# Attention rounds of eight key tiles in place of four, each max pair issued behind the score step of its own number

## Chip, cores and metric

One core of one Trainium2 chip runs the whole program in one launch. The time is the device time in microseconds (us) of that core; lower is better. Engines are named as in the profile: PE (TensorE matmuls), PEld (its weight loads), DVE (VectorE), ACT (ScalarE), POOL (GpSimd) and SP (SyncE, which only issues DMAs here); SPq and ACTq are DMA issues of those engines.

## The reference

Four layers of relative-position attention and a feed-forward block run on two batches of 1024 tokens (128 features, 16 heads of 64); the result is gated by a small mixture of experts, which runs first and is not touched.

```python
def layer_norm(x, g, b): ...
for i in range(L):                                   # L, H, D, DH = 4, 16, 128, 64
    qkv = h @ W_qkv[i]; q, k, val = split into heads
    kr = (r @ W_r[i]).reshape(s_len, H, DH)
    AC = jnp.einsum('bqhd,bkhd->bhqk', q + u, k)
    BD = jnp.einsum('bqhd,khd->bhqk', q + v, kr)
    prob = jax.nn.softmax((AC + BD) * inv_sqrt_d, axis=-1)
    vec = jnp.einsum('bhqk,bkhd->bqhd', prob, val).reshape(b, s_len, H * DH)
    h = layer_norm(h + vec @ W_o[i], ln1_g[i], ln1_b[i])
    ff = jax.nn.relu(h @ W_ff1[i] + b_ff1[i]) @ W_ff2[i] + b_ff2[i]
    h = layer_norm(ff, ln2_g[i], ln2_b[i])
x = x + s * silu(ffn(xn))
```

## The kernel before

Eight **stages** (4 layers x 2 batches) of eight **units** each (a pair of heads) make 64 units, n = 8s + p. A unit has 16 **score steps**: two halves of 512 queries times eight key tiles of 128 keys. One step is eight matmuls into two of the four PSUM banks of `sc` (four terms, two heads side by side in the array). ACT takes the exponential of both banks into `probs` (`exps`), and `weighted_values` multiplies it with V into the bank `pv`. A step may start when the exponential of the step two before has freed its banks.

The softmax subtracts a row maximum, so each unit also has 16 **max pairs** (`max_pair`): two matmuls, one a head, into two of the three banks of `mxp`, which DVE reduces (`max_reduce`, one custom instruction and one accumulator read a head). The second matmul of a pair waits for the first reduction of the pair before it. Max pairs run ahead of their unit by `FIRST_MAX` places. After the eighth pair of a half DVE writes `m_hi`, and SP moves it into `q_row` with eight DMAs (`max_rows`); the first step of a half needs it in its fourth term.

The order of all work is written out by hand, engine by engine, in **rounds**. In a round before: one max pair, two steps, then pair, step, pair, step, pair; then `weighted_values` of the four steps; then **chunks**: other matmuls that borrow the four `sc` banks, and whose evacuation the next steps wait for (`freed`). Chunks are the projections of the next unit (`proj`; ACT rounds the result in `hi_half`, DVE subtracts in `lo_half`), the sums of the exponentials (`sum`), the output projection of the unit before (`op`; DVE adds it in `add_projected`), layer norm (`lc`, `lw`) and feed-forward (`f1`, `f2`), both out of the table `POST`, and the values of the next stage (`v`, out of `VALUES`; ACT copies them to `st_val` and stores them). `NORM` says in which round the elementwise steps of layer norm stand on ACT and POOL.

The exponentials are summed over key tiles elementwise: POOL adds all of head 1 and half of head 0 (`first_sums`, `more_sums`), DVE the other half of head 0 (`head0_sums`, after its pairs and ahead of the chunks of the round). POOL also normalises (`normalise`) and splits weights (`split_w`).

A plain unit is one without `POST` and `VALUES` chunks. Ahead of the units a prologue computes 16 values chunks of stage 0 and the first `FIRST_MAX` pairs; behind them stands a tail (`TAIL`).

Of the kernel before, what the change touches and what calls it, by code (L numbers as in the profile page):

```python
# [7 lines left out]
PAIRS = HEADS // 2  # L8
# [10 lines left out]
FIRST_MAX = 11  # L19

POST = {(1, 0): [("lc", 0)], (1, 1): [("lw", 0), ("lc", 1)], (1, 2): [("lw", 1)], (2, 1): [("f1", 0), ("f1", 1)],
        (2, 2): [("f1", 2), ("f1", 3)], (2, 3): [("f1", 4), ("f1", 5)], (3, 0): [("f1", 6)], (3, 1): [("f1", 7), ("f2", 0)],
        (3, 2): [("f2", 1), ("lc", 2)], (3, 3): [("lw", 2), ("lc", 3)], (4, 0): [("lw", 3)]}
VALUES = {(5, 2): (0, 2), (5, 3): (2, 4), (6, 0): (4, 5), (6, 1): (5, 7), (6, 2): (7, 9), (6, 3): (9, 11), (7, 0): (11, 12),
          (7, 1): (12, 14), (7, 2): (14, 16)}


NORM = {"square": [5, 6, 15, 16], "root": [6, 7, 16, 17], "check": [7, 8, 17, 18], "scale": [8, 8, 19, 20],
        "correct": [8, 9, 18, 19], "rescale": [9, 10, 20, 20], "finish": [9, 10, 20, 20]}

SPLIT_V = [(2, 3), (3, 0), (3, 1), (3, 2)]
# [4 lines left out]
def build(nc, a, out_t):  # L36
# [9 lines left out]
    with ctx:  # L46
# [23 lines left out]
        zeros = sb("zeros", [128, HALF])  # L70
# [5 lines left out]
        probs = sb("probs", [128, 4, 2, HALF])  # L76
# [14 lines left out]
        junk = sb("junk", [128, 3, HALF])  # L91
# [55 lines left out]

        du, c_w, c_r = spare[0], (c_all[:, 0, :], c_all[:, 1, :]), spare[1]
# [8 lines left out]
        st_x, st_g = st_val[:, 0, :], st_val[:, 1, :]  # L157
# [63 lines left out]
        def pairs_of(n, r):  # L221

            at = [4 * r + i + FIRST_MAX for i in range(4)]
            return [(n + t // 16, t % 16) for t in at if n + t // 16 < UNITS]

        def chunks_of(n, r):

            s, p = n // PAIRS, n % PAIRS
            extra = []
            if s:  # L230
                H = 4 + 4 * (s - 1)
                for kind, i in POST.get((p, r), []):
                    extra.append((kind, {"lc": H + i - 4, "lw": H + i - 4, "f1": 8 * (s - 1) + i, "f2": 2 * (s - 1) + i}[kind]))
            if s < LAST and (p, r) in VALUES:
                extra += [("v", 16 * (s + 1) + i) for i in range(*VALUES[p, r])]
            out = []
            if n + 1 < UNITS:
                out += [("proj", 4 * (n + 1) + o) for o in ((0, 1), (2,), (3,), ())[r]]
            if r == 0 and n:
                out.append(("sum", n - 1))  # L240
            if r == 2 and n + 1 == UNITS:
                out.append(("last", 0))
            if r == 3 and n:
                out += [("op", 2 * n - 2), ("op", 2 * n - 1)]
            if r == 3 and n + 1 == UNITS:
                out.append(("op", 2 * n))
            out += extra
            return [(4 - len(out) + i, *use) for i, use in enumerate(out)]
# [19 lines left out]
        TAIL = [(0, "last", 1), (M2, "t", H_END), (2, "op", 2 * UNITS - 1), (3, "t", H_END + 1),  # L268
# [8 lines left out]
        def _(sp):  # L277
# [75 lines left out]
            def load_v(m, part):  # L353
                s, p = m // PAIRS, m % PAIRS
                ts = slice(4 * part, 4 * part + 4)
                need(sp, pv_done, 4 * (m - 1))
                for i in range(2):
                    sp.wait_ge(v_out[i], 64 * s + 32 * (part + 1))
# [62 lines left out]
            for n in range(UNITS):  # L421
# [8 lines left out]

                if n:
                    spread_sums(n - 1)
                if more:
                    load_c(n + 1, 1)
                max_rows(n, 1)
                if n:
                    spread_reciprocals(n - 1)

                if more:
                    load_v(n + 1, 0)  # L440

                    max_rows(n + 1, 0)
# [7 lines left out]
                if s == LAST and p == 0:  # L450
                    sp.wait_ge(g_out, 16 * BATCH)
                    for i in range(2):
                        sp.wait_ge(v_out[i], 64 * STAGES)
# [8 lines left out]
        def _(pe):  # L462
# [130 lines left out]
            def weighted_values(n, r):  # L593
                half, s = r // 2, n % 2
                if r % 2 == 0:
                    need(pe, pv_ev, 2 * n + half)
                if r < 2:
                    pe.wait_ge(v_in[s][r], 16 * (n // 2 + 1))
                for i in range(4):
                    step = 4 * r + i  # L600
                    kt = step % 8
                    pe.wait_ge(exp_done, 16 * n + step + 1)
                    for h in range(2):
                        last = nc.tensor.matmul(pv[64 * h:64 * h + 64, :], v_slot[:, s, kt, 64 * h:64 * h + 64],  # L604
                                                probs[:, i, h, :], start=(kt == 0), stop=(kt == 7))
# [102 lines left out]
            chunks = []  # L708
            for n in range(UNITS):
                for r in range(4):  # L710
                    pairs = pairs_of(n, r)
                    if pairs:
                        max_pair(*pairs[0])
                    for i in range(4):
# [647 lines left out]
```

## Time and profile before

| what | us |
|---|---|
| median of three runs (3357.46 to 3358.94) | 3358.9 |
| the profiled execution, own time | 3357.85 |
| its span, first to last instruction | 3356.1 |
| PE busy in the span | 3243.7 (97%) |
| DVE / POOL / ACT busy | 2545.3 / 2276.9 / 1758.6 |
| mean granted TensorE clock | 0.995 |

The span leaves 1.75 us of the execution's own time outside. Busy PE time counts modelled, overlapping matmul ends, so a share of 97% does not say that nothing is lost: losses are read from the distance between the starts of matmuls.

### The profile page before, as it was taken

How to read it: one execution, taken by the hardware profiler on the slowest of the kernel's cores; microseconds unless marked ns; L12 is line 12 of the kernel's file. 1: busy time of each engine (PE TensorE's matmuls, PEld its weight loads, DVE VectorE, ACT ScalarE, POOL GpSimd, SP SyncE). 2: the span in 40 equal slices, each digit the busy share in tenths (PEclk: the TensorE clock that was granted, in tenths of full speed). 3: DMA queues.
4: the chain of work that ended last, by engine and by line, in shares of the span. 5: the costliest groups of instructions: out<-in, count | busy, mean ns of one | idle time of the engine just before them, and what ended most of it. 6: DMA issues, size and time to landing. Idle time of an engine off the chain costs nothing.

```text
span 3356.1 us, 53379 instructions
## 1 busy us (share of the span) xinstructions
PE 3243.7 (97%) x17904; PEld 1816.7 (54%) x17904; DVE 2545.3 (76%) x5573; ACT 1758.6 (52%) x2230; POOL 2276.9 (68%) x1681
## 2 busy tenths in 40 slices
PE   5999999999999999999999999999999999999997
PEld 4675555555555555555555555555555555555553
DVE  6887887776877767776777768777777767777785
ACT  4784444455554555455554554555544555555543
POOL 3225776677767767777767767677767767677773
PEclk9999999999999999999999999999999999999998
DMA  2223222221232112221222222321122212322120
GB/s 92 83 68 110 57 57 70 82 62 41 51 94 64 46 45 82 79 57 45 57 85 69 50 51 66 88 61 47 47 82 76 50 47 69 87 64 57 41 64 17
DMA packets 334238, 214.76 MB, mean 64 GB/s; under 512 B 178500, under 2 KB 278980, under 8 KB 332932
## 3 DMA queue, kind: packets, MB, share of 16 engines
q1 hardware_dynamic: 324460, 176.73, 20.9%
q10 hardware_dynamic: 9504, 34.61, 2.6%
q8 instruction: 144, 2.36, 0.3%
q14 instruction: 130, 1.06, 0.1%
HBM read 173.16 MB, written 37.02 MB: 63 GB/s over the span
## 4 chain that ended last, share of the span: by engine, by line
PE 82%; ACT 8%; DVE 5%; issue 2%; POOL 1%; DMA 0%; SPq 0%; ACTq 0%; POOLq 0%; DVEq 0%
PE pv L604 26%; PE sc L590 24%; PE mxp L574 8%; PE sc L551 8%; ACT probs L901 5%; PE sc L629 4%; PE sc L636 2%; PE sc L612 2%; PE sc L643 2%; PE sc L562 1%; PE sc L563 1%; PE sc L564 1%; PE sc L666 1%; PE sc L661 1%; DVE k_lo L1064 1%
## 5 line engine op out<-in xcount | busy, mean ns | idle before, releaser
L1246 POOL TENSOR_TENSOR acc<-acc,probs 128x512 f32<-128x512 f32 x1024 | 1440.0, 1412 | 491.4 <-ACT probs L901 387.2
L1094 DVE CUSTOM_DVE_ANT_0 junk<-mxp,c_all 128x512 f32<-128x512 f32 x2048 | 1328.0, 688 | 336.2 <-PE mxp L574 328.8
L901 ACT ACTIVATE probs<-sc 128x1024 f32<-128x1024 f32 x1024 | 1029.1, 1026 | 430.1 <-PE sc L590 346.5
L604 PE MATMUL pv<-probs,v_slot 128*64 128x512 f32 x4096 | 935.4, 598 | 0.0
L1123 DVE TENSOR_TENSOR acc<-acc,probs 128x512 f32<-128x512 f32 x512 | 700.5, 1368 | 64.0 <-POOL acc L1239 25.8
L1239 POOL TENSOR_TENSOR acc<-probs 128x512 f32<-128x512 f32 x256 | 324.4, 1289 | 330.3 <-ACT probs L901 330.3
L604 PEld LDWEIGHTS pv<-probs,v_slot 128*64 128x64 f32 x4096 | 271.3, 136 | 502.0 <-issue 488.5
L574 PE MATMUL mxp<-k_hi,q_hi 64*128 64x512 f32 x2048 | 486.0, 433 | 1.3 <-issue 1.3
L590 PE MATMUL sc<-q_hi,k_hi 64*128 64x512 f32 x2048 | 444.2, 421 | 37.9 <-DVE k_lo L1081 15.8
L590 PE MATMUL sc<-q_row,k_row 64*128 64x512 f32 x2048 | 412.9, 390 | 0.3 <-DMA q_row<-m_hi 0.3
L590 PE MATMUL sc<-q_hi,k_lo 64*128 64x512 f32 x2048 | 412.0, 391 | 0.0
L590 PE MATMUL sc<-q_lo,k_hi 64*128 64x512 f32 x2048 | 411.8, 390 | 0.0
L574 PEld LDWEIGHTS mxp<-k_hi,q_hi 64*128 64x128 f32 x2048 | 251.3, 184 | 216.8 <-issue 153.4
L852 ACT ACTIVATE q_hi<-sc,u_cols 128x512 fp32r<-128x512 f32 x128 | 88.2, 689 | 411.2 <-PE sc L551 411.2
L590 PEld LDWEIGHTS sc<-q_hi,k_hi 64*128 64x128 f32 x2048 | 195.1, 184 | 173.7 <-ACT probs L901 103.2
L867 ACT ACTIVATE vec<-pv 128x512 f32<-128x512 f32 x128 | 76.6, 599 | 364.5 <-PE pv L604 364.5
L590 PEld LDWEIGHTS sc<-q_row,k_row 64*128 64x128 f32 x2048 | 201.3, 185 | 40.4 <-DMA q_row<-m_hi 0.7
L590 PEld LDWEIGHTS sc<-q_lo,k_hi 64*128 64x128 f32 x2048 | 200.8, 185 | 40.1
L590 PEld LDWEIGHTS sc<-q_hi,k_lo 64*128 64x128 f32 x2048 | 200.8, 185 | 26.8
L1081 DVE TENSOR_TENSOR k_lo<-sc,k_hi 128x512 fp32r<-128x512 f32 x128 | 88.2, 690 | 156.9 <-ACT k_hi L849 156.9
L1270 POOL TENSOR_TENSOR vec<-vec,rb 128x512 f32<-128x512 f32 x126 | 186.4, 1502 | 0.0
L1094 DVE DVE_READ_ACCUMULATOR2_ANT mx<- 128x1 f32 x2048 | 170.6, 83 | 0.0
(201 smaller groups left out, 3333.2 us busy)
## 6 DMA issues: line engine op xcount, KB each, us to landing
c_all<-c_scratch SPq DMA_DIRECT2D x128, 512.0 KB, 4.3
v_scratch<-st_val ACTq DMA_DIRECT2D x64, 512.0 KB, 2.7
v_slot<-v_scratch SPq DMA_DIRECT2D x128, 256.0 KB, 3.4
rb<-reciprocal_scratch SPq DMA_DIRECT2D x126, 256.0 KB, 4.1
q_row<-m_hi SPq DMA_DIRECT2D x1024, 0.5 KB, 2.0
w_raw<-in_W_qkv SPq DMA_DIRECT2D x64, 128.0 KB, 2.8
hid<-route_scratch SPq DMA_DIRECT2D x8, 1024.0 KB, 6.7
w_raw<-in_W_r SPq DMA_DIRECT2D x64, 64.0 KB, 2.7
```

The lines of the kernel that those rows point to most:

```text
L551: last = nc.tensor.matmul(dst, wt[:, k, :], x, start=(j == 0), stop=(j == len(ops) - 1))
L574: last = nc.tensor.matmul(mxp[:, (at + h) % 3, :], q_hi[hs, s, half * HALF + j * 128:half * HALF + (j + 1) * 128], k_hi[hs, s, c * HALF:(c ...
L590: last = nc.tensor.matmul(sc[:, r + h, :], key[hs, s, ks], query[hs, s, qs], start=(j == 0), stop=(j == 3))
L604: last = nc.tensor.matmul(pv[64 * h:64 * h + 64, :], v_slot[:, s, kt, 64 * h:64 * h + 64], probs[:, i, h, :], start=(kt == 0), stop=(kt == 7))
L629: nc.tensor.matmul(dst, w_o[:, p, :], vec[:, n % 2, half * HALF:(half + 1) * HALF], start=True, stop=True).then_inc(op_mm, 1)
L852: nc.scalar.activation(q_hi[:, m % 2, cs], src, ACT.Identity, bias=u_cols[:, p:p + 1]).then_inc(hi_done, 1)
L901: nc.scalar.activation(probs[:, step % 4, :, :], sc[:, r:r + 2, :], ACT.Exp, scale=SCALE).then_inc(exp_done, 1)
L1094: nc.vector.tensor_tensor_reduce(junk[:, (at + h) % 3, :], mxp[:, (at + h) % 3, :], c_all[:, h, c * HALF:(c + 1) * HALF], -1.0, 3.0e38, AL ...
L1123: nc.vector.tensor_tensor(acc[:, n % 2, half, 0, :], acc[:, n % 2, half, 0, :], probs[:, i, 0, :], ALU.add).then_inc(add_done[half][0], 1)
L1239: nc.gpsimd.tensor_tensor(acc[:, n % 2, half, h, :], probs[:, 0, h, :], probs[:, 1, h, :], ALU.add).then_inc(add_done[half][h], 1)
L1246: nc.gpsimd.tensor_tensor(acc[:, n % 2, half, h, :], acc[:, n % 2, half, h, :], probs[:, i, h, :], ALU.add).then_inc(add_done[half][h], 1)
L1270: nc.gpsimd.tensor_tensor(v, v, rb[:, half, :], ALU.mult).then_inc(norm_done, 1)
```

## The change

Rounds hold eight steps (two rounds a unit). Each step is followed by the pair of its number, and no pair stands in front of the first step. `probs` has eight buffers. Chunks of two old rounds stand in one list, with tables `POST`, `VALUES` and `NORM` written anew; a list longer than four wraps around the banks, and a chunk then waits for the one that had its bank. `FIRST_MAX` falls from 11 to 8. To make room in SBUF, `max_reduce` writes its output over its own input in PSUM instead of into `junk`; `st_val` holds one half of the values a slot, stored in twice as many DMAs of half the size; `zeros` is one column, broadcast; `xtok` and the final inputs reuse other buffers. SP's `max_rows` of a unit's second half now stands behind both `load_c`. POOL does two additions of head 0 a half ahead of head 1, and DVE four in a row. In the last unit the normalisation of its first half moves behind the last steps.

```diff
-FIRST_MAX = 11
+FIRST_MAX = 8
...
+NORM = {"root": [3, 3, 7, 9], "check": [3, 3, 7, 9], "scale": [3, 3, 7, 9],
...
-        junk = sb("junk", [128, 3, HALF])
...
-            at = [4 * r + i + FIRST_MAX for i in range(4)]
+            at = [8 * r + i + FIRST_MAX for i in range(8)]
...
+            if r == 1 and n:
+                mid[0].append(("op", 2 * n - 2))
+                mid[2].append(("op", 2 * n - 1))
+            if r == 1 and n + 1 == UNITS:
+                mid[1].append(("last", 0))
+            out = more[0] + mid[0] + more[1] + mid[1] + more[2] + mid[2] + more[3]
...
-                for r in range(4):
+                for r in range(2):
                     pairs = pairs_of(n, r)
-                    if pairs:
-                        max_pair(*pairs[0])
-                    for i in range(4):
-                        for where, kind, k in chunks:
-                            if i < 2 and where in (2 * i, 2 * i + 1):
-                                pe.wait_ge(*freed(kind, k))
-                        scores(n, 4 * r + i)
-                        if 0 < i < len(pairs):
+                    for i in range(8):
+                        for where in (2 * i, 2 * i + 1):
+                            if where in held:
+                                pe.wait_ge(*freed(*held.pop(where)))
+                        scores(n, 8 * r + i)
+                        if pairs:
                             max_pair(*pairs[i])
                     weighted_values(n, r)
...
-                if c == 0:
-                    need(act, v_out[t % 2], 16 * (4 * s + t // 2))
-                nc.scalar.activation(st_val[:, t % 2, c * HALF:(c + 1) * HALF], src, ACT.Copy).then_inc(v_ev, 1)
...
+                need(act, v_out[c], 16 * (8 * s + t))
+                nc.scalar.activation(st_val[:, c, :], src, ACT.Copy).then_inc(v_ev, 1)
+                act.wait_ge(v_ev, i + 1)
+                act.dma_start(v_dram[s % 2, t, :, c * HALF:(c + 1) * HALF], st_val[:, c, :]).then_inc(v_out[c], 16)
...
-                    nc.vector.tensor_tensor_reduce(junk[:, (at + h) % 3, :], mxp[:, (at + h) % 3, :], c_all[:, h, c * HALF:(c + 1) * HALF],
+                    nc.vector.tensor_tensor_reduce(mxp[:, (at + h) % 3, :], mxp[:, (at + h) % 3, :], c_all[:, h, c * HALF:(c + 1) * HALF],
...
-                for i in (2, 3):
-                    step = 4 * r + i
+                for i in range(2 if (n, half) == (UNITS - 1, 1) else 4, 8):
+                    step = 8 * half + i
```

**PE, end of a plain unit.** Before, its last round ends with one max pair (L574), four key tiles of weighted values (L604) and two output projections (L629); the next round opens with a pair and two steps (four rows of L590 each).

```order
L574 MATMUL mxp<-k_hi,q_hi 128x512 x2
L604 MATMUL pv<-probs,v_slot 64x512 x8
L629 MATMUL sc<-vec,w_o 128x512 x2
L574 MATMUL mxp<-k_hi,q_hi 128x512 x2
L590 MATMUL sc<-q_hi,k_hi 128x512 x2
```

Now, with the lines three or so further down, eight key tiles stand together and the last projection of the next unit (L554) stands between the two output projections.

```order
L577 MATMUL mxp<-k_hi,q_hi 128x512 x2
L606 MATMUL pv<-probs,v_slot 64x512 x16
L631 MATMUL sc<-vec,w_o 128x512
L554 MATMUL sc<-h_hi,w_hi 128x512
L554 MATMUL sc<-h_lo,w_hi 128x512
L554 MATMUL sc<-h_hi,w_lo 128x512
L631 MATMUL sc<-vec,w_o 128x512
L595 MATMUL sc<-q_hi,k_hi 128x512 x2
L595 MATMUL sc<-q_hi,k_lo 128x512 x2
L595 MATMUL sc<-q_lo,k_hi 128x512 x2
L595 MATMUL sc<-q_row,k_row 128x512 x2
L577 MATMUL mxp<-k_hi,q_hi 128x512 x2
```

The pair in front of the first step is gone, and each step is followed by a pair.

**DVE, the same place.** Before: the last reductions (L1094, the custom instruction and its accumulator read), two additions to the sums of head 0, two output projections added, then reductions again.

```order
L1094 ISA junk,mx<-mxp,c_all 128x512
L1094 ISA mx 128x1
L1123 TENSOR_TENSOR acc<-acc,probs 128x512 x2
L1131 TENSOR_TENSOR hT<-sc,hT 128x512 x2
L1094 ISA junk,mx<-mxp,c_all 128x512
```

Now `m_hi`, four additions, and the `lo_half` of the projection between the two that are added:

```order
L1092 ISA mxp,mx<-mxp,c_all 128x512
L1092 ISA mx 128x1
L1098 TENSOR_REDUCE m_hi<-mx 128x8
L1120 TENSOR_TENSOR acc<-acc,probs 128x512 x4
L1128 TENSOR_TENSOR hT<-sc,hT 128x512
L1082 SCALAR_TENSOR_TENSOR q_lo<-sc,u_cols,q_hi 128x512
L1128 TENSOR_TENSOR hT<-sc,hT 128x512
L1092 ISA mxp,mx<-mxp,c_all 128x512
```

The reductions of the round behind start after one more addition pair than before, and write to `mxp`.

**ACT, the values of stage 0 in the prologue.** Before, two copies and one store:

```order
L859 ACTIVATE st_val<-pv 128x512
L859 ACTIVATE st_val<-sc 128x512
L862 DMA v_scratch<-st_val 128x1024
L859 ACTIVATE st_val<-sc 128x512 x2
L862 DMA v_scratch<-st_val 128x1024
```

Now a store behind each copy:

```order
L859 ACTIVATE st_val<-pv 128x512
L861 DMA v_scratch<-st_val 128x512
L859 ACTIVATE st_val<-sc 128x512
L861 DMA v_scratch<-st_val 128x512
L859 ACTIVATE st_val<-sc 128x512
```

The third copy overwrites the slot of the first, which was stored one copy earlier.

## Rows read from the trace of the kernel before

**Rows 1.** The page, busy time: us (share of the span) xinstructions.
```profile
PE 3243.7 (97%) x17904; PEld 1816.7 (54%) x17904; DVE 2545.3 (76%) x5573; ACT 1758.6 (52%) x2230; POOL 2276.9 (68%) x1681
```
**Rows 2.** Timeline of PE, one round: start us, us, what [idle before <-releaser].
```profile
1520.38 0.50 PE L574 MATMUL mxp<-k_hi,q_hi 64*128 64x512 f32 x2
1520.72 0.39 PE L590 MATMUL sc<-q_hi,k_hi 64*128 64x512 f32 x2
...
1522.55 0.39 PE L574 MATMUL mxp<-k_hi,q_hi 64*128 64x512 f32 x2
1523.01 0.50 PE L590 MATMUL sc<-q_hi,k_hi 64*128 64x512 f32 x2
...
1525.18 0.55 PE L574 MATMUL mxp<-k_hi,q_hi 64*128 64x512 f32 x2
1525.66 3.65 PE L604 MATMUL pv<-probs,v_slot 128*64 128x512 f32 x16
1529.24 0.50 PE L551 MATMUL sc<-h_hi,w_hi 128*128 128x512 f32 x1
```
**Rows 3.** The chain that ended last, in the same round: start us, us, what.
```profile
1521.93 1.03 ACT probs L901
```
**Rows 4.** Timeline of PE: the first round and the last weighted values of the units.
```profile
280.77 0.50 PE L574 MATMUL mxp<-k_hi,q_hi 64*128 64x512 f32 x2 [1.34 <-issue]
...
3302.84 1.51 PE L604 MATMUL pv<-probs,v_slot 128*64 128x512 f32 x6
```
**Rows 5.** Timeline of PE: the longest wait of a layer-norm round.
```profile
1670.71 0.49 PE L590 MATMUL sc<-q_hi,k_hi 64*128 64x512 f32 x2 [1.29 <-DVE k_lo L1081]
```
**Rows 6.** Timeline of DVE, a late round of a plain unit.
```profile
403.10 0.69 DVE L1094 CUSTOM_DVE_ANT_0 junk<-mxp,c_all 128x512 f32<-128x512 f32 x1
403.72 0.08 DVE L1094 DVE_READ_ACCUMULATOR2_ANT mx<- 128x1 f32 x1
...
404.38 0.69 DVE L1094 CUSTOM_DVE_ANT_0 junk<-mxp,c_all 128x512 f32<-128x512 f32 x1
```
**Rows 7.** Timeline of PE in the same round.
```profile
403.76 0.58 PE L574 MATMUL mxp<-k_hi,q_hi 64*128 64x512 f32 x2
404.27 1.94 PE L604 MATMUL pv<-probs,v_slot 128*64 128x512 f32 x8
```
**Rows 8.** Timeline of PE, the first projection behind weighted values.
```profile
1504.13 0.51 PE L551 MATMUL sc<-h_hi,w_hi 128*128 128x512 f32 x1
1504.48 0.39 PE L551 MATMUL sc<-h_lo,w_hi 128*128 128x512 f32 x1
1504.71 0.40 PE L551 MATMUL sc<-h_hi,w_lo 128*128 128x512 f32 x1
```
**Rows 9.** Groups by line: xcount | busy us, mean ns of one | idle before.
```profile
L1246 POOL TENSOR_TENSOR acc<-acc,probs 128x512 f32<-128x512 f32 x1024 | 1440.0, 1412 | 491.4 <-ACT probs L901 387.2 <-POOL acc L1246 2.6
L1123 DVE TENSOR_TENSOR acc<-acc,probs 128x512 f32<-128x512 f32 x512 | 700.5, 1368 | 64.0 <-POOL acc L1239 25.8 <-ACT probs L901 7.7 <-POOL acc L1246 2.5
...
L1131 DVE TENSOR_TENSOR hT<-sc,hT 128x512 f32<-128x512 f32 x128 | 88.6, 692 | 61.7 <-PE sc L629 61.0
```
**Rows 10.** Timeline of SP's queue, one half's maxima.
```profile
1509.74 5.00 SPq L367 DMA_DIRECT2D q_row<-m_hi  x8
```
**Rows 11.** The page, DMA issues: KB each, median us from issue to landing.
```profile
q_row<-m_hi SPq DMA_DIRECT2D x1024, 0.5 KB, 2.0
```
**Rows 12.** Timeline of ACT in the prologue, first store and last copies.
```profile
263.04 0.33 ACTq L862 DMA_DIRECT2D v_scratch<-st_val  x1
...
279.58 1.08 ACT L859 ACTIVATE st_val<-sc 128x512 f32<-128x512 f32 x2 [0.92 <-DMA v_scratch<-st_val]
```
**Rows 13.** Line 862, the stores of values.
```profile
DMA to landing us min/median/max: 2.6/2.7/5.4
```
**Rows 14.** Timeline of DVE, the reciprocal of the last unit's first half.
```profile
3294.90 3.36 DVE L1112 RECIPROCAL rb<-sc 128x512 f32<-128x512 f32 x1 [1.24 <-POOL vec L1270]
```
**Rows 15.** Groups by line, ACT: operands in PSUM (sc) and in SBUF (hid).
```profile
L859 ACT ACTIVATE st_val<-sc 128x512 f32<-128x512 f32 x124 | 74.1, 599 | 53.1 <-PE sc L564 47.6 <-DMA v_scratch<-st_val 0.9
...
L780 ACT ACTIVATE hid<-hid 128x512 f32<-128x512 f32 x28 | 17.7, 631 | 0.9
```
**Rows 16.** Timeline of DVE, a subtraction from SBUF to SBUF (experts).
```profile
89.86 0.69 DVE L1064 TENSOR_TENSOR q_lo<-acc,q_hi 128x512 fp32r<-128x512 f32 x1 [0.91 <-ACT q_hi L833]
```

More of the change, by code:

```diff
@@ L228, in chunks_of @@
             s, p = n // PAIRS, n % PAIRS
-            extra = []
+            more = [[], [], [], []]
             if s:
                 H = 4 + 4 * (s - 1)
-                for kind, i in POST.get((p, r), []):
-                    extra.append((kind, {"lc": H + i - 4, "lw": H + i - 4, "f1": 8 * (s - 1) + i, "f2": 2 * (s - 1) + i}[kind]))
+                for at, uses in enumerate(POST.get((p, r), [])):
+                    for kind, i in uses:
+                        more[at].append((kind, {"lc": H + i - 4, "lw": H + i - 4, "f1": 8 * (s - 1) + i, "f2": 2 * (s - 1) + i}[kind]))
             if s < LAST and (p, r) in VALUES:
-                extra += [("v", 16 * (s + 1) + i) for i in range(*VALUES[p, r])]
-            out = []
-            if n + 1 < UNITS:
-                out += [("proj", 4 * (n + 1) + o) for o in ((0, 1), (2,), (3,), ())[r]]
+                first = 16 * (s + 1) + sum(sum(VALUES[k]) for k in VALUES if k < (p, r))
+                front, behind = VALUES[p, r]
+                more[0] += [("v", first + i) for i in range(front)]
+                more[3] += [("v", first + front + i) for i in range(behind)]
+            mid = [[], [], []]
+            if n + 1 < UNITS:
+                for at, o in (((0, 0), (1, 1), (2, 2)), ((1, 3),))[r]:
+                    mid[at].append(("proj", 4 * (n + 1) + o))
+            if r == 1 and n:
[4 more added lines that the diff above has]
+            out = more[0] + mid[0] + more[1] + mid[1] + more[2] + mid[2] + more[3]
             if r == 0 and n:
                 out.append(("sum", n - 1))
[L241 to L248, printed above, removed]
+            return [((4 - len(out) + i) % 4, *use) for i, use in enumerate(out)]
         def freed(kind, i):
@@ L591, in scores, with weighted_values @@
                 last.then_inc(st_done, 1)
[L593 to L598, printed above, removed]
-                for i in range(4):
-                    step = 4 * r + i
-                    kt = step % 8
-                    pe.wait_ge(exp_done, 16 * n + step + 1)
+            def weighted_values(n, half):
+                s = n % 2
+                need(pe, pv_ev, 2 * n + half)
+                for kt in range(8):
+                    if half == 0 and kt % 4 == 0:
+                        pe.wait_ge(v_in[s][kt // 4], 16 * (n // 2 + 1))
+                    pe.wait_ge(exp_done, 16 * n + 8 * half + kt + 1)
                     for h in range(2):
                         last = nc.tensor.matmul(pv[64 * h:64 * h + 64, :], v_slot[:, s, kt, 64 * h:64 * h + 64],
-                                                probs[:, i, h, :], start=(kt == 0), stop=(kt == 7))
+                                                probs[:, kt, h, :], start=(kt == 0), stop=(kt == 7))
                 last.then_inc(pv_done, 1)
@@ L1155, in _ @@
                 s, p = n // PAIRS, n % PAIRS
-                for r in range(4):
+                for r in range(2):
                     pairs = pairs_of(n, r)
-                    for m, t in pairs[:2]:
+                    for m, t in pairs[:4]:
                         max_reduce(m, t)
@@ L1161, in _ @@
                         reciprocals(n - 1)
-                    for m, t in pairs[2:]:
+                    for m, t in pairs[4:]:
                         max_reduce(m, t)
                     head0_sums(n, r)
-                    if 0 < s < LAST and (p, r) == (5, 1):
+                    if 0 < s < LAST and (p, r) == (5, 0):
                         h_low(s + 1)
@@ L1232, in _, with first_sums @@
                     split_w(0)
-            def first_sums(n, r, h):
-                half = r // 2
-                for i in range(2):
-                    pool.wait_ge(exp_done, 16 * n + 4 * r + i + 1)
+            def first_sums(n, half, h):
+                pool.wait_ge(exp_done, 16 * n + 8 * half + 2)
                 need(pool, sum_mm, n - 1)
@@ L1240, in first_sums, with more_sums @@
                                         ALU.add).then_inc(add_done[half][h], 1)
-            def more_sums(n, r, h, i):
-                half, step = r // 2, 4 * r + i
+            def more_sums(n, half, h, i):
+                step = 8 * half + i
                 pool.wait_ge(exp_done, 16 * n + step + 1)
```

133 lines of the change are left out of this document (64 added, 69 removed).

## The prediction

> **What bounds the kernel now.** I read the page first, then the timeline of PE over a few units, then the chain of waits, then DVE, ACT, POOL and SP at the same places. PE is busy 97% of the span and DVE 76% [rows 1], so the time is PE's, and what is left to win lies in the spacing of its matmuls. A round shows it [rows 2]. Pair 0 starts at 1520.38, step 0 at 1520.72, pair 1 at 1522.55, step 2 at 1523.01, pair 3 at 1525.18, the weighted values at 1525.66: 5.28 us from the first start to the weighted values. Steps 0 and 1 take 1.83 us together, 0.915 each, and a pair that nobody delays takes 0.23 (below). Four of each are 4.58; the other 0.70 are losses. Step 2 comes 0.46 behind pair 1 instead of 0.23 and restarts slowly, since it waits for the exponential of step 0, which runs 1.03 us from 1521.93 [rows 3]; entering and leaving the round costs the rest. I read all 256 rounds in this way, from 280.77 to the last weighted values at 3302.84 [rows 4]: together 1389 us, of which 195 rounds stand near 5.28, 42 near 5.57 and 19 at 6.6 on average. The long ones wait for the evacuation of a chunk, up to 1.29 us in the rounds in which ACT does layer norm ahead of it [rows 5].
>
> **Inside the new rounds.** A step and a pair are 0.915 + 0.23 = 1.145 us of PE. DVE is slower. In a round in which it was late, the first reductions of two pairs start 1.28 apart (403.10 and 404.38) [rows 6], though the two reductions occupy it for 0.62 each (403.10 to 403.72), 1.24. The reason is a loop: the accumulator read ends at 403.80, only then may the second matmul of the next pair go; the pair and its 0.58 end at 404.34 [rows 7], and DVE starts 0.04 later. So from the second pair on a step costs 1.285, not 1.145. That is also more than half of the 2.29 from step 0 to step 2 (1520.72 to 1523.01), so the wait for exponentials goes and a wait for DVE takes its place.
>
> A round of eight, counted from the start of step 0: step 0 with a slow first matmul (0.34 for 0.23, as at 1520.38 to 1520.72) 1.02; pair 0's 0.39 and the 0.04 to DVE give its first reduction at 1.45; the eighth begins at 1.45 + 7 x 1.285 = 10.45; the weighted values begin 0.11 before it (404.27 against 404.38), at 10.34. Two old rounds are 10.56 at best. 127 rounds of 10.34 and the last, which has no pairs and goes by exponentials (about 2.4 per two steps, 9.4), make 1323 in place of 1389: **-66 us**.
>
> **Joints.** Each unit has two blocks of weighted values and chunks fewer. A block's entry costs 0.12 (1504.13 to 1504.48 against 0.23 from 1504.48 to 1504.71) [rows 8], and I take the same or a little less for its exit. That is 0.4 a unit, less one switch of the kind of matmul that the order op, proj, op adds: 0.3 on 63 units, **-19 us**.
>
> **Boundaries, now without a pair as cover.** Behind the last pair DVE works about 1.6 more (0.11, two reductions at 0.62, `m_hi`), then four additions at 1.37 [rows 9] until about 7.1 behind the start of the weighted values. These take 2 x 3.58 - 0.08 = 7.08 (1525.66 to 1529.24 for four), and a chunk 0.7 to 1.4 more, so the first `op_add` or `lo_half` isn't late. At the end of a unit the projection ends 0.96 before the block does; ACT's `hi_half` and DVE's `lo_half` and `op_add` (about 0.69 each, as the addition in [rows 9]) end some 1.3 behind the block, and step 1 wants that bank at 1.25 (step 0 and pair 0). I charge 0.25 with the slow restart, on the 30 units where no other chunk stands behind: **+7.5**. In (p, r) = (5, 0) the two operations of `h_low` stand between the additions and `lo_half`, at 0.69 to 1.37 each; the block's 11.8 cover all but about 1 of it, in six stages: **+6**; the layer-norm waits of old have their elementwise work under the weighted values now, and are in the -66. In the last stage four final operations (at 0.69 to 1.37, some 4 in all) stand ahead of the evacuation of the chunks, as before: **+4** again.
>
> POOL does ten additions a half and two normalisations a unit, at 1.41 [rows 9]: behind the first two exponentials (about 3.5 into the round) it needs 17 us in the second half of a unit, until 20.3, where the round is 10.34 + 7.08 + 2.8 = 20.2. With `split_w` (2.0) it is ready at 2.3 of the next round and wanted at 3.5: 1.2 to spare. SP moves maxima in 5.0 us and 2.0 to land [rows 10, 11]; behind `m_hi` at 1.7 that is 8.7, and the fourth term of the first step wants them at 7.08 + 2.8 + 1.0 = 10.9. In the other half they stand behind one more `load_c` issue (0.4) and have the longer chunk list. Both hidden, by 2 us.
>
> **Prologue and tail.** The copies of the values ran from about 261.9 (two copies ahead of the first store at 263.04) to 280.66, 18.8 us [rows 12]. Now a slot of `st_val` must be stored before each reuse: a copy of 0.60, its issue, and a landing of 2.6 [rows 13], less if half the bytes land sooner, make 2.9 to 3.3 for two values chunks. Seven of these and the last two copies (1.6) end at 283.8 to 286.6: 3 to 6 later, and a pair less in front: **+4.4**. In the tail the reciprocal of 3.36 [rows 14] ran beside the last steps, which it held up; now it stands alone ahead of the second: **+4** (the held-up steps are in the -66).
>
> **The output in PSUM.** No DVE instruction of this trace writes PSUM. The nearest rows are reads. DVE takes 692 ns with one operand in PSUM [rows 9] and 0.69 us with both in SBUF [rows 16]: no difference. ACT takes 599 from PSUM and 631 from SBUF [rows 15]: 32 less. So the price of a reduction changes by d between -0.032 and +0.032; I take 0, since DVE's own row is the nearer. With d the loop becomes the larger of 1.285 + d and 1.24 + 2d, 7 times in 127 rounds: 28 us either way at the ends. `zeros` broadcast on POOL keeps its element count; I price it at nothing, with POOL's 1.2 us as cover.
>
> The Trainium skill (Perfetto Trace Analysis, Optimizing Scalar/DVE Operations) gives DVE a fixed access overhead of about 60 ns on SBUF and 125 on PSUM. The trace does not show that for reads (692 ns and 0.69 us), and no run here shows it for writes; by its difference the estimate would be d = 0.065, a loop of 1.37, +76 us, and about 3375.
>
> **The sum** is made against the profiled execution's 3357.85, 1.75 outside its span and 1.05 below the median: 3357.85 - 66 - 19 + 7.5 + 6 + 4 + 4.4 + 4 = **3299 us**.
>
> **Rivals.** *DVE's writes are dearer (slower).* Reading and writing the same bank makes the reduction longer; DVE paces seven of eight steps, so each 0.01 of d costs 10 to 18 us. From d = 0.06 nothing is left of the gain; at 0.10 the loop is 1.44 and the time 3299 + 889 x 0.155 = 3437 (889 is 7 x 127). Against it: reads show no difference. Chance 0.13. The rule of the Trainium skill (Perfetto Trace Analysis, Optimizing Scalar/DVE Operations) lies on this side. *The boundaries take it back (no change).* If POOL's 1.2 us or DVE's order runs out, each round loses about 0.45 us at its first steps: 128 x 0.45 = 58, 3358. For it: DVE's chain at the end of a unit is late already, and additions of DVE and POOL stretch each other. Against it: the lists that have chunks behind give 1 to 4 us of cover. Chance 0.07. *A small price* (d near 0.03 or 0.2 a round at boundaries): 3318 to 3350, chance 0.15. *DVE's writes are cheaper:* no SBUF write any more; d = -0.03 gives 3271, and if the handshake overlaps as well, steps near 1.2 give about 3230. Chance 0.15. *The forecast*, 3280 to 3318: 0.50.
>
> Less than 0.2% (7 us) cannot be told from no change. Faster 0.80, same 0.07, slower 0.13. The range goes from 3258 to 3352, past both ends of d with the boundary costs; outside lie the slower case and half of no change, and a few in 100 below.
>
> **What would show it.** In the trace after: starts of reductions 1.28 to 1.29 apart inside a round; a reduction still near 0.69 us; 10.3 from the first step to the weighted values and 7.08 from there to the chunks; no wait of ACT's `probs` or PE's steps for exponentials; step 1 after a plain unit waiting 0.2 for `op_add`; the first step at about 285. Wrong would be: a longer reduction, a wait of step 0 in every round, or maxima landing late.

## The result, and the profile after

| what | us |
|---|---|
| before, median of six runs (3353.64 to 3358.94) | 3357.14 |
| changed, median of six runs (3339.14 to 3349.36) | 3341.39 |
| forecast | 3299 |
| profiled execution of the changed kernel, its span | 3339.14, 3337.2 |

The ratio is 0.9957, 95% interval 0.9945 to 0.9969: the change gains 0.43%, where 1.75% was forecast. The direction was right and the size was not.

I set the 128 new rounds against the 256 old ones, as the prediction did, each measured from its first step or pair to its weighted values, from there to its chunks, and from there to the next round:

| us | before | after | difference | forecast |
|---|---|---|---|---|
| first step or pair | 280.8 | 280.2 | -0.6 | +4.4 |
| inner rounds, sum | 1389.3 | 1411.1 | +21.8 | -66 + 7.5 + 6 + 4 |
| weighted values, sum | 917.4 | 898.2 | -19.2 | |
| chunks, sum | 718.9 | 693.4 | -25.5 | -19 with the values |
| behind the last weighted values | 49.7 | 54.2 | +4.5 | +4 |

The inner rounds came out 70 us dearer than forecast and the joints 26 cheaper. One round shows both. PE's timeline of a plain unit, which answers to [rows 2] (start us, us, what):

```profile
366.04 0.50 PE L595 MATMUL sc<-q_hi,k_hi 64*128 64x512 f32 x2
...
367.07 0.40 PE L577 MATMUL mxp<-k_hi,q_hi 64*128 64x512 f32 x2
367.46 0.50 PE L595 MATMUL sc<-q_hi,k_hi 64*128 64x512 f32 x2
...
374.82 0.80 PE L577 MATMUL mxp<-k_hi,q_hi 64*128 64x512 f32 x2
...
376.16 0.81 PE L577 MATMUL mxp<-k_hi,q_hi 64*128 64x512 f32 x2
376.89 7.09 PE L606 MATMUL pv<-probs,v_slot 128*64 128x512 f32 x32
383.91 0.50 PE L554 MATMUL sc<-h_hi,w_hi 128*128 128x512 f32 x1
...
406.61 1.13 PE L631 MATMUL sc<-vec,w_o 128*128 128x512 f32 x2
...
409.22 0.50 PE L595 MATMUL sc<-q_hi,k_hi 64*128 64x512 f32 x2
```

From 366.04 to 376.89 are 10.85 us, forecast 10.34. Neighbouring pairs stand 1.34 apart, forecast 1.285. The weighted values take 7.02, forecast 7.08, and the chunks at the end of the unit 2.61. The groups by line show what grew on DVE (xcount | busy us, mean ns of one | idle before):

```profile
L1092 DVE CUSTOM_DVE_ANT_0 mxp<-mxp,c_all 128x512 f32<-128x512 f32 x2048 | 1378.3, 716 | 234.3 <-PE mxp L577 231.9
...
L1092 DVE DVE_READ_ACCUMULATOR2_ANT mx<- 128x1 f32 x2048 | 290.1, 142 | 0.0
```

The same line of the kernel before (durations in ns: min/median/max), and who waited for it:

```profile
L1094 DVE CUSTOM_DVE_ANT_0 junk<-mxp,c_all x2048: 660/687/694, 263.1 to 3278.4; 128x512 f32<-128x512 f32 x187
L1094 DVE DVE_READ_ACCUMULATOR2_ANT mx<- x2048: 74/84/86, 263.7 to 3279.1; 128x1 f32 x187
...
  PEld mxp L574: 13.3, 60
```

In the mean the custom instruction grew by 4% (688 to 716 ns) and the accumulator read behind it from 0.083 to 0.142 us, each of 2048 times. The waits of the changed kernel (total us, times, longest) show who pays, 255.7 us where it was 13.3:

```profile
PEld mxp L577 <- DVE mx L1092: 255.7, 773, 0.5
```

DVE's timeline in a steady stretch, which answers to [rows 6]:

```profile
413.45 0.70 DVE L1092 CUSTOM_DVE_ANT_0 mxp<-mxp,c_all 128x512 f32<-128x512 f32 x1
414.07 0.14 DVE L1092 DVE_READ_ACCUMULATOR2_ANT mx<- 128x1 f32 x1
414.07 0.73 DVE L1092 CUSTOM_DVE_ANT_0 mxp<-mxp,c_all 128x512 f32<-128x512 f32 x1
414.72 0.14 DVE L1092 DVE_READ_ACCUMULATOR2_ANT mx<- 128x1 f32 x1
414.80 0.70 DVE L1092 CUSTOM_DVE_ANT_0 mxp<-mxp,c_all 128x512 f32<-128x512 f32 x1
```

The second reduction still starts 0.62 behind the first. But the first read now ends 0.76 behind the start (413.45 to 414.21), not 0.70 as in [rows 6], and only then may the second matmul of the next pair go. With the 0.54 from there to the end of the pair and the 0.04 to DVE that makes 1.34 or 1.35, and 771 neighbouring pairs stand between 1.34 and 1.36 apart.

**Rounds that stand out.** Three rounds at p = 6, in stages 2, 4 and 6, take 14.07, 14.30 and 12.89 us, where the one in stage 0 takes 10.88. PE's timeline of the first of them, ahead of it the first step of all (in brackets the idle time before, and what ended it):

```profile
280.16 0.80 PE L595 MATMUL sc<-q_hi,k_hi 64*128 64x512 f32 x2 [6.31 <-issue]
...
1302.77 0.79 PE L595 MATMUL sc<-q_hi,k_hi 64*128 64x512 f32 x2 [1.93 <-ACT st_val L859]
1303.33 0.66 PE L595 MATMUL sc<-q_hi,k_lo 64*128 64x512 f32 x2
1303.75 0.66 PE L595 MATMUL sc<-q_lo,k_hi 64*128 64x512 f32 x2
```

Step 1 waits for a copy of values, and ACT's timeline says that this copy waited for the store that held its slot:

```profile
1302.07 0.60 ACT L859 ACTIVATE st_val<-sc 128x512 f32<-128x512 f32 x1 [1.53 <-DMA v_scratch<-st_val]
```

Stores land in 2.0 us in the median, those four (1290 to 1306) in 3.4, with the feed-forward weights on the way at the same time:

```profile
v_scratch<-st_val ACTq DMA_DIRECT2D x4, 256.0 KB, 3.4
...
w_f<-in_W_ff SPq DMA_DIRECT2D x2, 256.0 KB, 4.9
```

The wait costs more than its 1.93 us: behind it the matmuls stand 0.42 apart instead of 0.23. The table by stretches (us, busy times, PEclk, DMA share, GB/s) has the granted clock at half there, 1.2 GHz, and again in the first round, where PE had been without work for 6.31 us before 280.16:

```profile
1302.50:1306.00 3.50, 3.23 (x16) 2.80 (x18) 0.70 (x3) 2.21 (x3) 0.00 (x0) 0.51 0.21 79
280.00:285.40 5.40, 5.24 (x24) 4.49 (x26) 1.98 (x5) 2.08 (x3) 0.00 (x0) 0.50 0.44 139
```

The first round of all took 12.78. Over the three long rounds the clock was 0.88, 0.88 and 1.00: the third had such a wait without the fall, and is the shortest.

### The profile page after: what moved, and what is told of

Read it like the earlier page. It is cut to its first block, busy times and chain, and to the rows that moved or that the text cites. A ratio compares the mean times of both kernels' runs of the same rounds, so it can differ in the third digit from the quotient of the medians.

```text
span 3337.2 us, 53485 instructions
## 1 busy us (share of the span) xinstructions
PE 3241.7 (97%) x17904; PEld 1819.7 (55%) x17904; DVE 2686.4 (80%) x5575; ACT 1780.1 (53%) x2230; POOL 2269.1 (68%) x1679
## 4 chain that ended last, share of the span: by engine, by line
PE 85%; DVE 8%; ACT 3%; DMA 2%; issue 2%; POOL 1%; ACTq 0%; SPq 0%; DVEq 0%; POOLq 0%
PE sc L595 26%; PE pv L606 25%; PE mxp L577 11%; PE sc L554 7%; PE sc L631 3%; DVE mxp L1092 2%; DVE acc L1120 2%; PE sc L638 2%; PE sc L645 2%; PE sc L614 2%; DMA v_scratch<-st_val 2%; PE sc L668 1%; PE sc L663 1%; PE sc L565 1%; ACT st_val L859 1%
## 5 line engine op out<-in xcount | busy, mean ns | idle before, releaser
L1092 DVE CUSTOM_DVE_ANT_0 mxp<-mxp,c_all 128x512 f32<-128x512 f32 x2048 | 1378.3, 716 | 234.3 <-PE mxp L577 231.9
L577 PE MATMUL mxp<-k_hi,q_hi 64*128 64x512 f32 x2048 | 717.3, 434 | 1.7
L595 PE MATMUL sc<-q_hi,k_hi 64*128 64x512 f32 x2048 | 639.1, 446 | 25.8 <-issue 6.3
L595 PE MATMUL sc<-q_hi,k_lo 64*128 64x512 f32 x2048 | 553.4, 393 | 0.0
L595 PE MATMUL sc<-q_lo,k_hi 64*128 64x512 f32 x2048 | 552.1, 392 | 0.0
L595 PE MATMUL sc<-q_row,k_row 64*128 64x512 f32 x2048 | 550.4, 391 | 0.0
L577 PEld LDWEIGHTS mxp<-k_hi,q_hi 64*128 64x128 f32 x2048 | 346.0, 184 | 277.2 <-DVE mx L1092 255.7
L595 PEld LDWEIGHTS sc<-q_row,k_row 64*128 64x128 f32 x2048 | 314.5, 185 | 36.8
L595 PEld LDWEIGHTS sc<-q_lo,k_hi 64*128 64x128 f32 x2048 | 314.4, 185 | 36.2
L595 PEld LDWEIGHTS sc<-q_hi,k_lo 64*128 64x128 f32 x2048 | 315.9, 186 | 28.2
L1092 DVE DVE_READ_ACCUMULATOR2_ANT mx<- 128x1 f32 x2048 | 290.1, 142 | 0.0
```

The source lines that it names most:

```text
L577: last = nc.tensor.matmul(mxp[:, (at + h) % 3, :], q_hi[hs, s, half * HALF + j * 128:half * HALF + (j + 1) * 128], k_hi[hs, s, c * HALF:(c ...
L595: last = nc.tensor.matmul(sc[:, r + h, :], key[hs, s, ks], query[hs, s, qs], start=(j == 0), stop=(j == 3))
L1092: nc.vector.tensor_tensor_reduce(mxp[:, (at + h) % 3, :], mxp[:, (at + h) % 3, :], c_all[:, h, c * HALF:(c + 1) * HALF], -1.0, 3.0e38, ALU ...
```

## The experiments

Ratios are to runs of the kernel before on the same chip, with 95% intervals. Its medians on the chips used lie between 3355.7 and 3357.6, so a difference between kernels that ran on two chips is good to about 2 us.

**The kernel before, with the output in PSUM alone.**

```
-  tensor_tensor_reduce(junk[:, (at + h) % 3, :], mxp[:, (at + h) % 3, :], ...
+  tensor_tensor_reduce(mxp[:, (at + h) % 3, :], mxp[:, (at + h) % 3, :], ...
```

> The kernel before with one edit: the reductions write their output over their own input in PSUM instead of into junk; rounds of four stay. Theory A (the output in PSUM lengthens what follows the reduction): the accumulator read takes about 0.14 us in place of 0.084 and the custom instruction about 0.715 in place of 0.688, as in the changed kernel; pairs that are 1.145 of PE apart then hold PE up more often (13.3 us in all before), between 0 and 0.1 us a round over 256 rounds, so 3357 to 3383, taken as 3368. Rival B (the reductions are longer because of the order of the new rounds, not because of where they write): the read stays at 0.084 and the time at 3357, within 4.

3377.43 us, ratio 1.0059 (1.0045 to 1.0072). The groups by line:

```profile
L1094 DVE DVE_READ_ACCUMULATOR2_ANT mx<- 128x1 f32 x2048 | 290.6, 142 | 0.0
```

The long read comes with the output's place, in the old order too; B falls, and the time lies in A's range, above the middle of it. The inner rounds sum to 1405.9, 16.6 more than before. A further 9 us of the profiled execution lie ahead of the rounds (first pair at 290.0), where the granted clock was 0.57 from 260 to 281 and had been 1.00. Why it fell there stays open.

**The changed kernel, with the output in SBUF.** Room for two slots comes from `st_val`, which moves into a part of `hid`.

```
-  tensor_tensor_reduce(mxp[:, (at + h) % 3, :], mxp[:, (at + h) % 3, :], ...
+  if h: need(dve, mx_red, at)
+  tensor_tensor_reduce(junk[:, h, :], mxp[:, (at + h) % 3, :], ...
```

> The changed kernel with the reductions' output back in SBUF (two slots of junk; the two slots of st_val lie in a part of hid that is idle then, so nothing else changes). Theory A: accumulator read 0.084, first reductions of neighbouring pairs 1.28 to 1.29 apart instead of 1.34 to 1.36, a round's first step to its weighted values 10.3 to 10.5 instead of 10.8 to 11.0; 7 x 127 x 0.06 = 53 us less, 3288, at most 8 to either side. Rival B (a pair behind every step is what makes the loop 1.34): spacing stays, time 3341 within 5. Rival C (only the write over the own input costs, inside the custom instruction): the custom instruction falls by 0.03, the read stays, and 10 to 28 us are won.

3294.1 us, ratio 0.9812 (0.9799 to 0.9826), 47 less than the changed kernel.

```profile
L1095 DVE DVE_READ_ACCUMULATOR2_ANT mx<- 128x1 f32 x2048 | 170.6, 83 | 0.0
```

757 neighbours stand 1.28 to 1.30 apart and the inner rounds sum to 1367.1, 44 less. A holds, B and C fall.

**Four slots for the values.**

```
-  st_val = sb("st_val", [128, 2, HALF])
+  st_val = hid[:, 2:4, :].rearrange("p a (c n) -> p (a c) n", c=2)
...
-  need(act, v_out[c], 16 * (8 * s + t))
+  need(act, v_out[i % 4], 16 * (4 * s + t // 2))
...
```

> The changed kernel with four slots for the values on their way out (st_val in the idle half of hid) in place of two; the output of the reductions stays in PSUM. Theory A (the long rounds of p = 6 in even stages, 14.07, 14.30 and 12.89 us instead of 10.87, wait for a store of values that lands late): the three rounds fall to about 10.9, 8.6 us; the copies of the prologue no longer wait for their stores (36.2 us of waits over 38 copies, part of it beside other work), 2 to 5 us more; 3341 to about 3329. Rival B (the stores only land late because the loads of the feed-forward weights share the DMA engines, and what comes next then waits for the same loads): the rounds stay long, 3338 or more.

3325.1 us, ratio 0.9904 (0.989 to 0.9917), 16 less. PE's timeline of the round that took 14.07, now 11.02:

```profile
1292.62 0.50 PE L595 MATMUL sc<-q_hi,k_hi 64*128 64x512 f32 x2
...
1293.87 0.42 PE L595 MATMUL sc<-q_hi,k_hi 64*128 64x512 f32 x2
```

Step 1 follows pair 0 without a wait, so the slot was what was missing, though the loads are the same. The first step stands at 275.0, 5.2 earlier.

**Both edits in one kernel**, the output in SBUF and the four slots.

> Both edits in one kernel: output of the reductions in SBUF and four slots for the values. Theory A: the two gains add, 3341 - 53 - 12 = 3276, between 3266 and 3286. Rival: the shorter loop brings ACT's values or DVE's late work at the joints nearer to the steps and gives some of it back, 3290 or more.

3276.17 us, ratio 0.9759 (0.9745 to 0.9772). The two gains, 47 and 16, would make 3278: they add.

**Which of the two reads matters.** The same as the SBUF kernel above, with only one of a pair's two outputs in SBUF.

```
first alone:   tensor_tensor_reduce(mxp[:, (at + h) % 3, :] if h else junk[:, 0, :], ...
second alone:  tensor_tensor_reduce(junk[:, t % 2, :] if h else mxp[:, (at + h) % 3, :], ...
```

> The changed kernel, with the output of the first reduction of each pair in SBUF and that of the second still over its input in PSUM. Theory H (the loop runs through the end of the first reduction's accumulator read, which releases the second matmul of the next pair): reads alternate 0.084 and 0.142, first reductions stand 1.28 to 1.30 apart, time 3341 - 50 = 3291, within 8. Rival D (DVE's own time for two reductions and two reads is what counts): only half of the gain, about 1.315 apart, 3314, within 8.

> The counterpart: the second reduction of each pair writes SBUF, the first its own input in PSUM. Theory H: the first read stays at 0.142, first reductions stay 1.34 apart, time 3341, within 6. Rival D: 1.315 apart, 3314, within 8.

First alone 3295.26 us (0.9814, 0.9798 to 0.983), as with both in SBUF. Second alone 3341.49 (0.9953, 0.9938 to 0.9968), as with both in PSUM. DVE's timeline of the first:

```profile
432.35 0.69 DVE L1093 CUSTOM_DVE_ANT_0 junk<-mxp,c_all 128x512 f32<-128x512 f32 x1
432.97 0.08 DVE L1093 DVE_READ_ACCUMULATOR2_ANT mx<- 128x1 f32 x1
432.97 0.70 DVE L1093 CUSTOM_DVE_ANT_0 mxp<-mxp,c_all 128x512 f32<-128x512 f32 x1
433.58 0.14 DVE L1093 DVE_READ_ACCUMULATOR2_ANT mx<- 128x1 f32 x1
433.64 0.69 DVE L1093 CUSTOM_DVE_ANT_0 junk<-mxp,c_all 128x512 f32<-128x512 f32 x1
```

and of the second:

```profile
434.74 0.70 DVE L1093 CUSTOM_DVE_ANT_0 mxp<-mxp,c_all 128x512 f32<-128x512 f32 x1
435.36 0.14 DVE L1093 DVE_READ_ACCUMULATOR2_ANT mx<- 128x1 f32 x1
...
436.09 0.70 DVE L1093 CUSTOM_DVE_ANT_0 mxp<-mxp,c_all 128x512 f32<-128x512 f32 x1
```

The second read is long in the one and short in the other, and the loop is 1.29 and 1.35 all the same. H holds to a few us, D falls: half of the long reads cost everything, the other half nothing. Nor is it the custom instruction of the first reduction: in the mean it takes 692 ns in the one and 700 in the other, 8 more, and the loop is 60 longer.

**Opening the loop.** In the kernel with both gains, each matmul of a pair signals DVE by itself.

```
     for h in range(2):
         last = nc.tensor.matmul(mxp[:, (at + h) % 3, :], ...)
-    last.then_inc(mx_mm, 1)
+        last.then_inc(mx_mm, 1)
...
-    dve.wait_ge(mx_mm, 16 * m + t + 1)
     for h in range(2):
-        if h: need(dve, mx_red, at)
+        need(dve, mx_red, at + h - 1)
+        dve.wait_ge(mx_mm, at + h + 1)
```

> The kernel with SBUF output and four value slots (3276.2), and each matmul of a max pair now signals DVE by itself, so that the first reduction of a pair needn't wait for the second matmul, which waits for DVE. Theory H (the loop between DVE and PE is what costs 1.285 in place of DVE's own 1.24): first reductions 1.23 to 1.25 apart inside a round, 889 x 0.045 = 40 us less, 3236, at least 3252 or less. Rival (DVE can't start the next reduction sooner, since its accumulator read or its own waits fill the 0.04 to 0.08): 1.28 apart, 3276 within 6.

3248.8 us, ratio 0.9678 (0.9663 to 0.9692): 27 less of the 40 expected, the best of all kernels here. DVE's timeline:

```profile
405.08 0.69 DVE L1095 CUSTOM_DVE_ANT_0 junk<-mxp,c_all 128x512 f32<-128x512 f32 x1
...
405.69 0.69 DVE L1095 CUSTOM_DVE_ANT_0 junk<-mxp,c_all 128x512 f32<-128x512 f32 x1
...
406.30 0.69 DVE L1095 CUSTOM_DVE_ANT_0 junk<-mxp,c_all 128x512 f32<-128x512 f32 x1
```

The reductions follow each other at 0.61, first to first 1.22. The handshake was the loop. In the mean a unit's second round falls by 0.37, near 7 x 0.06, and its first round by 0.11 only; what holds the first rounds stays open.

**The same with the output in PSUM.**

```
-  need(dve, mx_red, at + h - 1)
...
-  tensor_tensor_reduce(junk[:, h, :], mxp[:, (at + h) % 3, :], ...
+  tensor_tensor_reduce(mxp[:, (at + h) % 3, :], mxp[:, (at + h) % 3, :], ...
```

> The same kernel (3248.8) with the reductions' output over their input in PSUM again, so that it keeps the long accumulator read but not the loop through it. Theory H (the read costs only because a matmul waits for its end): no difference, 3249 within 8. Rival D (the long read also takes DVE's time): 53 us more, 3302 within 10.

3292.38 us, ratio 0.9812 (0.9795 to 0.9828), 44 more. H's expectation failed here, and D's came to within its 10 us. DVE's timeline:

```profile
1141.80 0.73 DVE L1093 CUSTOM_DVE_ANT_0 mxp<-mxp,c_all 128x512 f32<-128x512 f32 x1
...
1142.45 0.73 DVE L1093 CUSTOM_DVE_ANT_0 mxp<-mxp,c_all 128x512 f32<-128x512 f32 x1
...
1143.10 0.73 DVE L1093 CUSTOM_DVE_ANT_0 mxp<-mxp,c_all 128x512 f32<-128x512 f32 x1
```

Back to back, a reduction into PSUM takes 0.65 of DVE, one into SBUF 0.61. With the handshake that was hidden (the second reduction ended ahead of the wait for PE); without it 1.30 against 1.22 counts. So the output in PSUM has two prices, and which one is paid depends on what paces.

**Another bank.** In the changed kernel, each reduction writes the bank of the one before it, and waits for the end of that one.

```
-  need(pe, mx_red, at - 2 + h)
+  need(pe, mx_red, at - 1 + h)
...
+  need(dve, mx_red, at + h)
-  tensor_tensor_reduce(mxp[:, (at + h) % 3, :], mxp[:, (at + h) % 3, :], ...
+  tensor_tensor_reduce(mxp[:, (at + h + 2) % 3, :], mxp[:, (at + h) % 3, :], ...
```

> The changed kernel, with each reduction's output in another bank of mxp than its input: that of the reduction before it. For that each reduction has to wait for the end of the one before, and the matmul that fills a bank for one reduction more, so the time is longer for that reason alone (a loop of 1.5 to 1.7, 3480 to 3650) and only the durations count. Theory P (any output in PSUM makes the accumulator read long): read about 0.14. Rival S (only writing over the own input, in one bank, does): read about 0.084, as with output in SBUF.

```profile
L1093 DVE DVE_READ_ACCUMULATOR2_ANT mx<- x2048: 136/141/144, 258.2 to 3943.7; 128x1 f32 x187
```

P holds: the read is long with the output in another bank too. The time, 4022.83 in one run, says nothing of that, since each reduction and each matmul now waits for one reduction more; I had counted a loop of 1.5 to 1.7 for those waits, and it is 2.13 to 2.14.

**Where the pair stands.** In the kernel with both gains, each pair in front of the step of its number.

```
-  scores(n, 8 * r + i)
   if pairs:
       max_pair(*pairs[i])
+  scores(n, 8 * r + i)
```

> The kernel with SBUF output and four value slots (3276.2), with each max pair in front of the score step of its number instead of behind it. If the place of the first pair matters through DVE's start: eighth reduction at 0.43 + 7 x 1.285 = 9.4, step 7 behind it 1.0, weighted values at 10.3 to 10.4 instead of 10.4 to 10.6, and one more pair as cover for the late evacuations; DVE is often still busy with those at a round's start, so 0 to 25 us less, 3264. Rival: the pair holds the first step back by 0.3 in each round and gains nothing, 128 x 0.3 = 38 us more, 3314.

3291.11 us, ratio 0.9803 (0.9788 to 0.9817), 15 more than 3276.17. DVE's timeline at the end of a plain unit; the next round begins with its pair at 405.40:

```profile
406.00 0.68 DVE L1132 TENSOR_TENSOR hT<-sc,hT 128x512 f32<-128x512 f32 x1
406.60 0.68 DVE L1096 CUSTOM_DVE_ANT_0 junk<-mxp,c_all 128x512 f32<-128x512 f32 x1
```

DVE is at the additions of the unit's end, so the early pair waits, the second pair waits for it, and step 1 behind both. Neither size was right: behind the first step the pair is better placed, by about 0.5 in the first rounds of some 25 units, at whose start DVE is late, and by little or nothing elsewhere.

**The last pair among the weighted values**, and **both output projections together**, both in the best kernel.

```
last pair:      +  if kt == 0 and pair: max_pair(*pair)
...
ops together:   -  mid[2].append(("op", 2 * n - 1))
                +  mid[0].append(("op", 2 * n - 1))
```

> The kernel with SBUF output, four value slots and a signal for each matmul (3248.8), with the eighth pair of each round moved behind the first key tile of the weighted values. If seven reductions at 1.24 still pace the steps: step 7 starts behind pair 6, the weighted values at about 9.6 instead of 10.2 to 10.3, the pair costs 0.25 there, DVE ends its work about 0.5 later; 127 x 0.4 = 50 us less, 3200, within 15. Rival: DVE's additions and subtractions at the joints become late by as much and step 1 waits for them, 3249 within 8.

> The same kernel (3248.8) with both output projections of a unit issued one behind the other and the projection of the next unit behind them. If each switch between kinds of matmul costs 0.3, as the forecast took, 63 x 0.3 = 19 us less, 3230. Rival (the switch costs nothing, since op, proj, op takes 2.62 us in the changed kernel and the separate lists of before took 1.91 and 0.89): 3249 within 5, or more where DVE's second addition now stands in front of its subtraction.

The first, 3291.89 us (0.9808, 0.9794 to 0.9823), is 43 more. PE's timeline:

```profile
370.35 1.08 PE L607 MATMUL pv<-probs,v_slot 128*64 128x512 f32 x4
371.36 0.50 PE L578 MATMUL mxp<-k_hi,q_hi 64*128 64x512 f32 x2
371.78 6.23 PE L607 MATMUL pv<-probs,v_slot 128*64 128x512 f32 x28
```

In a second round the steps save 0.3 (9.91 for 10.21) where I had counted 0.6, the pair costs 0.42 (371.36 to 371.78) where I had counted 0.25, and it splits the weighted values, which take 7.17 for 7.02. So taking a pair out of the steps frees little more than the pair's own 0.23.

The second, 3278.03 us (0.9771, 0.9757 to 0.9786), is 29 more. PE's timeline at the end of a unit:

```profile
398.63 1.13 PE L632 MATMUL sc<-vec,w_o 128*128 128x512 f32 x2
400.00 1.13 PE L632 MATMUL sc<-vec,w_o 128*128 128x512 f32 x2 [0.25 <-POOL vec L1269]
...
401.75 0.50 PE L596 MATMUL sc<-q_hi,k_hi 64*128 64x512 f32 x2
```

3.12 from the first projection to the next step instead of 2.61, and 0.25 of it is a wait for POOL's second normalisation, which the projection between the two covered. For that wait this run can't show what a switch between kinds of matmul costs. Nor did the forecast take 0.3 for it: its -19 is 0.3 on 63 units, 0.4 for the blocks less 0.1 for the switch.

**The kernel before with a signal for each matmul.** The edit of mx_mm above and nothing else.

> The kernel before with a signal for each matmul of a max pair and nothing else. PE waits for DVE's reductions there for 13.3 us in all, so 0 to 13 us less, 3350. If instead the handshake cost every round of four something that the waits don't show (0.1 for 256 rounds), 26 us less, 3331.

3351.66 us, ratio 0.9989 (0.9979 to 0.9998): 4 less, just clear of the noise. Rounds of four were not paced by the handshake; rounds of eight are.

## Why the forecast missed

**The output in PSUM: the step that failed.** I took d = 0, because reading PSUM costs DVE nothing that the rows showed [rows 9, 16]. That is still so: the same addition takes 686 ns now. Writing it is another thing: the read behind the reduction went from 0.083 to 0.142, and the loop through that read from 1.285 to 1.345. So d was 0.06, in the term 1.285 + d; the other term, 1.24 + 2d, did not count, as the second reduction still starts 0.62 behind the first. By the prediction's own count that is 7 x 127 x 0.06 = 53 us; taking it away gave 47. The bounds of d, -0.032 to +0.032, came from rows of the wrong kind, reads in place of a write. The rival with a chance of 0.13 had the direction, though not the reason: another bank is as dear. Its "nothing is left" at d = 0.06 did not come, because the joints gave more than was counted. That the change still gained 16 us is luck.

By the Trainium skill (Perfetto Trace Analysis, Optimizing Scalar/DVE Operations) the access overhead of DVE is about 60 ns on SBUF and about 125 on PSUM; the prediction's estimate from it was d = 0.065. The trace agrees for the accumulator read behind a write (59 ns more), and in part for reductions back to back (0.04 us more). For operands that are read (686 to 692 ns against 0.69 us) and for the distance of the first reduction to the second (0.62 us either way) the runs show no difference.

**Inside the new rounds: the loop was right, the rest of the round too short.** The loop was named with its length; with the output in SBUF it is 1.28 to 1.30, and the two kernels that split the pair show that it runs through the first read. PE's waits for the exponentials (`probs`) went, as said, from 103.2 us to 12.1. But the second round of a unit takes 10.60 in the kernel with both edits and not 10.34. DVE's timeline of one there, with step 0 at 424.39 and pair 0 at 425.43:

```profile
425.97 0.69 DVE L1096 CUSTOM_DVE_ANT_0 junk<-mxp,c_all 128x512 f32<-128x512 f32 x1 [1.14 <-PE mxp L578]
...
429.83 0.69 DVE L1096 CUSTOM_DVE_ANT_0 junk<-mxp,c_all 128x512 f32<-128x512 f32 x1
...
431.06 0.25 DVE L1107 RECIPROCAL rcp<-rc 128x16 f32<-128x16 f32 x1
431.23 0.69 DVE L1096 CUSTOM_DVE_ANT_0 junk<-mxp,c_all 128x512 f32<-128x512 f32 x1
```

The first reduction starts 0.54 behind its pair, where the sum took 0.39 + 0.04. The kernel before had shown 0.54 as well (pair at 1520.38 [rows 2], its reduction at 1520.92). And a reciprocal, which stands in no term of the sum, comes between the fourth pair and the fifth and makes that interval 1.40. These two, 0.12 and 0.11, are 15 us in 63 rounds. That is read from the trace; no run takes either away.

**Joints: sized wrong, to the good.** -19 were forecast, 0.3 a unit; -44.7 came, 0.7 a unit, although a wait of 4.0 for the last stage's final operations lies in it. The weighted values gave 0.14 a round (two blocks of 3.58 became one of 7.02). The chunks of a plain unit went from 7.70 (3.30, 1.60, 0.89 and 1.91) to 7.31 (4.69 and 2.62), 25 over 63 units. So a block's entry and exit cost more than the 0.2 that was taken; which of the two, no run shows.

**Boundaries, in part.** The plain unit's end behaved as said: step 1 starts 0.39 behind pair 0 (367.07 to 367.46) in place of 0.23. The four final operations of the last stage hold step 0 up by 4.0, as priced; that wait lies in the chunks' sum, not in the inner rounds. The +6 for `h_low` never came: the rounds behind it take 10.98 to 11.01 us, as other second rounds do. The first rounds at p = 2 had no price of their own, and take 11.16 in seven stages where those at p = 3 and 4 take 10.78; why stays open. What I did not see are the rounds at p = 6: I priced the smaller slots of `st_val` in the prologue only, though `VALUES` uses them in seven stages. They cost 8.6 us in three rounds, and with the later and slower first round four slots win 16 in all.

**Prologue and tail.** The first step came at 280.2, not 285: half the bytes land in 2.0 us and not in 2.6, which over seven reuses of a slot is an estimated 4. But PE then ran at half clock for 5.4 us, and the round took 1.9 more than others. The slots account for 0.8 of that: with four of them the first round still takes 11.99, at a granted clock of 0.50 from 276 to 279.4, behind 2.89 us without work. The tail's +4 came as +4.5.

Together: the inner rounds were 70 us dearer than forecast. The output in SBUF took 44.0 off them, four slots 11.1, both edits 55.7 (1411.1 to 1355.4). Of the 15 that are left, the second rounds hold 16, against the 6 for `h_low` that did not come; the other 5 lie in first rounds. The joints gave 26 back and the prologue 5, which makes the 3339 of the profiled execution out of 3299; the median is 3341.

## What to carry to other kernels

When two engines hand work to and fro through few buffers, find the instruction whose end releases the other one and price every edit by what it does to that end, not by the length of the instructions around it: here one of two equal reads cost 46 us and the other nothing. A move of an output that is made only for room belongs in that search; room elsewhere for 4 KB a partition was worth 47 us, three times the whole change. And a buffer that shrinks is to be priced at each of its uses, the rare ones too.

## What the runs showed of the hardware

The accumulator read takes 0.083 us behind a reduction into SBUF and 0.142 behind one into PSUM, in its own bank or another; back to back such reductions take 0.61 and 0.65 of DVE. Reading PSUM showed no such price: an addition takes 0.686 to 0.692 with one operand there and 0.69 with both in SBUF. TensorE's granted clock was 0.51, 1.2 GHz, over the 3.5 us from 1302.5, behind a wait of 1.93, and 0.50 over 5.4 us behind 6.31 without work, and matmuls stood 0.42 to 0.43 apart instead of 0.23 for that time: a stall of PE can be dearer than it reads.
